# Layer 0 of a two-layer graph attention: maxima by halves of both tiles in turn, float32r turns for the preparation, and new orders for even and odd steps

### What does this kernel compute?

```python
def L0(x1, x2, v, adj):               # x1 = x, N = 2048, 8 heads of 32
    q = x1.reshape(n, 8, -1).transpose(1, 0, 2) * SCALE
    k = x2.reshape(n, 8, -1).transpose(1, 0, 2)
    vv = v.reshape(n, 8, -1).transpose(1, 0, 2)
    scores = jnp.einsum('hnd,hmd->hnm', q, k)
    scores = jnp.where(adj > 0, scores, NEG_FILL)
    attn = jax.nn.softmax(scores, axis=-1)
    return jnp.einsum('hnm,hmd->hnd', attn, vv).transpose(1, 0, 2).reshape(n, -1)

def L1(h, adj, W):
    Wh = h @ W.T
    norms = jnp.linalg.norm(Wh, axis=1, keepdims=True)
    sim = Wh @ Wh.T / (norms * norms.T + EPS)
    mask = (adj > 0) | jnp.eye(N, dtype=bool)
    alpha = jax.nn.softmax(jnp.where(mask, sim, -jnp.inf), axis=1)
    return alpha @ Wh

x = layernorm(x + L0(x, x2, v, adj))
out = layernorm(x + L1(x, adj, W))
```

### What does the change do?

Score units of a step are counted by halves: unit c is tile c % 2 and half c // 2 (before: tile c // 2, half c % 2), so that the maxima go first half of tile 0, first half of tile 1, second half of tile 0, second half of tile 1. The preparation's turns, and those of the first head, run in float32r with a float32r copy of the identity, and stand in odd steps. Each of three engines has one order for even and one for odd steps, and the copies are shared out anew: 15 in eight steps are VectorE's (before: 19).

```diff
-    PREP_STEPS = {1: (0, 1), 2: (11, 12)}
-    PREP_STEPS.update({h: (FIRST_STEP[h] - NB + 2, FIRST_STEP[h] - NB + 4) for h in range(3, HEADS)})
+    PREP_STEPS = {1: (0, 1), 2: (11, 13)}
+    PREP_STEPS.update({h: (FIRST_STEP[h] - NB + 3, FIRST_STEP[h] - NB + 5) for h in range(3, HEADS)})
...
+    PE_ORDER = ("V0 V1 V2 V3 T0 T1 S12 S13 T2 T3 T4 F T5 T6 T7 S20 S21",
+                "V0 V1 V2 V3 T0 T1 S12 T2 P T3 T4 S13 T5 T6 T7 S20 S21")
+    ACT_ORDER = ("O0 C0 C1 C2 C3 C4 C5 C6 E0 C7 E1",
+                 "C0 C1 C2 C3 C4 C5 E0 C6 E1 C7")
+    DVE_ORDER = ("C1 M0 M1 M2 M3 F0 C5 C6 C7",
+                 "C1 M0 M1 M2 P0 M3 C5 C6 C7")
...
     def units_of(k):
-        u = [("qk", k + 1, 2), ("qk", k + 1, 3)]
-        if k % 2 == 0:
-            u.append(("fin", k))
-        if k in PREPS:
-            u.append(("prep", k))
-        u += [("qk", k + 2, 0), ("qk", k + 2, 1)]
+        u = []
+        for op in PE_ORDER[k % 2].split():
+            if op[0] == "S":
+                u.append(("qk", k + int(op[1]), int(op[2])))
+            elif op == "F" and k % 2 == 0:
+                u.append(("fin", k))
+            elif op == "P" and k in PREPS:
+                u.append(("prep", k))
...
-    PE_ORDER = "V0 V1 V2 V3 S12 T0 T1 T2 S13 T3 T4 F T5 P S20 T6 T7 S21"
-    ACT_ORDER = "C0 C1 O0 C2 C3 C4 C5 E0 C6 C7 E1"
-    DVE_ORDER = "M0 M1 C1 M2 M3 F0 P0 C5 C6 C7"
-    DVE_UNITS = [(6, 7), (5, 6, 7), (6, 7), (6, 7), (5, 7), (5, 6, 7), (5, 6), (1, 6, 7)]
+    DVE_UNITS = [(5, 6), (6, 7), (5, 6), (6, 7), (7,), (6, 7), (6, 7), (5, 7)]
...
             def prep(i, slot, n, made):
                 take_unit(n)
                 pe.wait_ge(parts_made, made)
                 for t in range(8):
-                    mm = pe.transpose(score_ps[:, slot, t * P:(t + 1) * P],
-                                      parts[i][:, t, :, :].bitcast(F32).rearrange("p a b -> p (a b)"), ident[:])
+                    mm = pe.transpose(score_ps[:, slot, t * P:(t + 1) * P].bitcast(F32R),
+                                      parts[i][:, t, :, :].rearrange("p a b -> p (a b)"), ident_r[:])
...
             def scores(s, c, slot, n):
-                b, t = head_of(s) % 2, tile_of(s) + c // NCH
+                b, t = head_of(s) % 2, tile_of(s) + c % QT
...
-                    c0 = (c % NCH) * CH + i * 512
+                    c0 = (c // QT) * CH + i * 512
...
             def mask_scores(s, c):
-                i, h = c // NCH, c % NCH
+                i, h = c % QT, c // QT
...
                 if h:
-                    dve.wait_ge(unit_emptied, n)
+                    dve.wait_ge(unit_emptied, unit("qk", s, i)[1] + 1)
```

More of the change, by code:

```diff
@@ L191, in build @@
             w_raw = sb0("w_raw", [P, KT, D])
+            ident_r = sb0("ident_r", [P, P], F32R)
             with ExitStack() as masking:
@@ L463, in _ @@
             for t in range(NT):
-                sp.wait_ge(unit_emptied, unit("qk", STEPS - NB + t // QT, (t % QT) * NCH + 1)[1] + 1)
+                sp.wait_ge(unit_emptied, unit("qk", STEPS - NB + t // QT, QT + t % QT)[1] + 1)
                 sp.dma_start(mask[:, t, :], mask_dram[:, t * P:(t + 1) * P], transpose=True).then_inc(mask_turned[t // CT], 16)
@@ L522, in _ @@
             pool.wait_ge(const_made, 1)
+            nc.gpsimd.tensor_copy(ident_r[:], ident[:]).then_inc(const_made, 1)
             nc.gpsimd.memset(sum_cols[:], 0.0).then_inc(const_step, 1)
@@ L590, in turn_first @@
                 for t in range(8):
-                    mm = pe.transpose(banks[t // 4][:, (t % 4) * P:(t % 4 + 1) * P],
-                                      dst[:, t, :, :].bitcast(F32).rearrange("p a b -> p (a b)"), ident[:])
+                    mm = pe.transpose(banks[t // 4][:, (t % 4) * P:(t % 4 + 1) * P].bitcast(F32R),
+                                      dst[:, t, :, :].rearrange("p a b -> p (a b)"), ident_r[:])
                 mm.then_inc(first_filled, 1)
@@ L609, in scores @@
                     pe.wait_ge(first_q, 1)
-                elif s == 0 and c == 1:
+                elif s == 0 and c == QT:
                     pe.wait_ge(first_k, 3)
-                elif head_of(s) == 0 and t == NT // 2 and c == 0:
+                elif head_of(s) == 0 and tile_of(s) == NT // 2 and c == 0:
                     pe.wait_ge(far_q, 2)
@@ L670, in prepare @@
                         prep(i, *unit("prep", k), (h - 1) * 4 + i * 2 + 2)
-                for op in PE_ORDER.split():
+                for op in PE_ORDER[k % 2].split():
                     kind, args = op[0], [int(a) for a in op[1:]]
@@ L688, in pv_body @@
                 mm.then_inc(pv_done, 1)
-            pe.wait_ge(const_made, 5)
+            pe.wait_ge(const_made, 6)
             for i in range(WARM):
@@ L701, in _ @@
             pe.wait_ge(far_lo, 1)
+            pe.wait_ge(first_k, 3)
             turn_first(3, turn_banks)
@@ L890, in step @@
             def step(k):
-                for op in ACT_ORDER.split():
+                for op in ACT_ORDER[k % 2].split():
                     kind, i = op[0], int(op[1])
@@ L897, in step @@
                     elif kind == "E" and k + 1 < STEPS:
-                        exp_tile(unit("qk", k + 1, 2 * i + 1)[1], k + 1, i)
+                        exp_tile(unit("qk", k + 1, QT + i)[1], k + 1, i)
             def step0():
@@ L905, in step0 @@
                         i = (u - 5) // 2
-                        exp_tile(unit("qk", 1, 2 * i + 1)[1], 1, i)
+                        exp_tile(unit("qk", 1, QT + i)[1], 1, i)
             def first_his():
@@ L931, in _ @@
             for i in range(QT):
-                exp_tile(unit("qk", 0, 2 * i + 1)[1], 0, i)
+                exp_tile(unit("qk", 0, QT + i)[1], 0, i)
             step0()
@@ L938, in root_var @@
                 if c == 0:
-                    act.wait_ge(const_made, 5)
+                    act.wait_ge(const_made, 6)
                 nc.scalar.activation(rstd[:, c * CT:(c + 1) * CT], mean_var[:, c * CT:(c + 1) * CT, 1], ACT.Ln,
@@ L1116, in step @@
             def step(k):
-                for op in DVE_ORDER.split():
+                for op in DVE_ORDER[k % 2].split():
                     kind, i = op[0], int(op[1])
                     if kind == "M" and k + 1 < STEPS:
-                        if head_of(k + 1) == 0 and i % 2 == 0 and tile_of(k + 1) + i // 2 in DVE_MASKS:
-                            make_mask(tile_of(k + 1) + i // 2)
+                        if head_of(k + 1) == 0 and i < QT and tile_of(k + 1) + i in DVE_MASKS:
+                            make_mask(tile_of(k + 1) + i)
                         mask_scores(k + 1, i)
@@ L1138, in _ @@
                     make_mask(s * QT + i)
-                    mask_scores(s, 2 * i)
-                    mask_scores(s, 2 * i + 1)
+                    mask_scores(s, i)
+                for i in range(QT):
+                    mask_scores(s, QT + i)
             prep(0)
```

### Where does the old version spend its time?

How to read it: one execution, slowest core, us unless ns; L and a number is a source line. 1 busy time by engine, 2 the same in 40 slices (tenths; PEclk the granted TensorE clock), 3 DMA queues, 4 the chain that set the end, 5 groups by cost and what they waited for, 6 DMA issues and landing times. The chain is left out here.

```text
span 761.7 us, 16162 instructions
## 1 busy us (share of the span) xinstructions
PE 715.7 (94%) x6120; PEld 568.6 (75%) x6120; DVE 622.0 (82%) x1091; ACT 565.8 (74%) x860; POOL 165.9 (22%) x203
## 2 busy tenths in 40 slices
PE   6789999999999999999999999999977999989895
PEld 5558777777787787777777777777646998979785
DVE  4978998988989889899988988989455768767666
ACT  4659998898899899889899988988659745425111
POOL 3039971101101100110110000025561221212221
PEclk9989999999999999999999999999998999999999
DMA  9983417502430350270242032665200000000000
GB/s 274 302 210 119 159 59 195 96 16 57 140 69 6 84 163 15 57 194 15 57 120 62 2 70 50 145 127 122 46 1 0 1 1 28 1 28 2 1 28 29
DMA packets 97372, 60.03 MB, mean 79 GB/s; under 512 B 85264, under 2 KB 89616, under 8 KB 95248
## 3 DMA queue, kind: packets, MB, share of 16 engines
q1 hardware_dynamic: 95232, 58.73, 30.2%
q10 hardware_dynamic: 2064, 0.26, 0.3%
HBM read 25.43 MB, written 10.49 MB: 47 GB/s over the span
## 5 line engine op out<-in xcount | busy, mean ns | idle before, releaser
L638 PE MATMUL turn_ps<-ident,prob 128*128 128x128 f32 x2048 | 260.0, 273 | 0.1
L874 ACT ACTIVATE prob<-prob,neg_max 128x2048 f32<-128x2048 f32 x128 | 257.6, 2021 | 1.2 <-DVE neg_max L1069 1.2
L638 PEld LDWEIGHTS turn_ps<-ident,prob 128*128 128x128 f32 x2048 | 236.4, 141 | 26.5 <-issue 0.6
L882 ACT COPY pt<-turn_ps 128x512 f32<-128x512 f32 x360 | 193.8, 603 | 63.5 <-PE turn_ps L638 62.2
L618 PE MATMUL score_ps<-k_hl,q_hl 128*128 128x512 f32 x512 | 185.7, 445 | 12.1 <-DVE neg_max L1069 6.8
L1069 DVE CUSTOM_DVE_ANT_0 prob<-score_ps,mask,neg_max 128x1024 f32<-128x1024 f32 x128 | 164.3, 1284 | 32.0 <-PE score_ps L618 18.4
L1069 DVE CUSTOM_DVE_ANT_0 prob<-score_ps,mask 128x1024 f32<-128x1024 f32 x128 | 155.7, 1216 | 3.1 <-PE score_ps L618 2.8
L686 PE MATMUL o_ps<-pt,raw_v 128*32 128x256 f32 x2048 | 125.9, 386 | 0.3 <-DVE pt L1096 0.3
L618 PEld LDWEIGHTS score_ps<-k_hl,q_hl 128*128 128x128 f32 x512 | 77.8, 192 | 46.4 <-DVE neg_max L1069 34.8
L1096 DVE COPY pt<-turn_ps 128x512 f32<-128x512 f32 x152 | 98.6, 684 | 15.9 <-PE turn_ps L638 13.2
L686 PEld LDWEIGHTS o_ps<-pt,raw_v 128*32 128x32 f32 x2048 | 60.3, 110 | 57.6 <-issue 25.5
(11 more groups left out here) (124 smaller groups left out, 591.2 us busy)
## 6 DMA issues: line engine op xcount, KB each, us to landing
adj_in<-in_adj SPq DMA_DIRECT2D x12, 1024.0 KB, 6.6
mask_kept<-mask SPq DMA_DIRECT2D x16, 512.0 KB, 5.0
q_hl<-stage SPq DMA_DIRECT2D x56, 128.0 KB, 2.3
k_hl<-stage SPq DMA_DIRECT2D x56, 128.0 KB, 2.4
attn<-in_adj SPq DMA_DIRECT2D x4, 1024.0 KB, 9.2
raw_q<-in_x SPq DMA_DIRECT2D x8, 256.0 KB, 5.8
raw_v<-in_v SPq DMA_DIRECT2D x8, 256.0 KB, 3.4
x_raw<-in_x SPq DMA_DIRECT2D x1, 2048.0 KB, 9.7
```

Source lines behind the costliest of these rows:

```text
L638: mm = pe.transpose(turn_ps[bank_of(s, u)][:, j * P:(j + 1) * P], prob[:, (s % 2) * QT + i, (g * TG + j) * P:(g * TG + j + 1) * P], ident[:])
L874: nc.scalar.activation(prob[:, slot, :], prob[:, slot, :], ACT.Exp, bias=neg_max[:, r, 1:2], scale=-1.0, accum_out=row_sum[:, r:r + 1]).th ...
L882: nc.scalar.copy(pt[:, g * TG:(g + 1) * TG, i * P:(i + 1) * P], turn_ps[bank_of(s, u)][:].rearrange("p (a b) -> p a b", a=TG)).then_inc(ac ...
```

### What were the times without the change?

| | |
|---|---|
| median of 3 runs | 762.99 us |
| profiled execution, its own time | 763.5 us |
| its span in the trace | 761.7 us |
| TensorE matmul busy | 715.7 us, 94% |
| VectorE busy | 622.0 us, 82% |
| ScalarE busy | 565.8 us, 74% |
| GpSimd busy | 165.9 us, 22% |
| granted TensorE clock, mean | 0.985 |

### Faster or slower?

Change in run time: -0.29%.

The new kernel takes 761.50 us (median of 11 runs, 758.74 to 763.29) against 763.59 us before (11 runs, 762.28 to 764.78): a ratio of 0.9971, interval 0.9958 to 0.9985. It is faster, by 2 us and not by the 16 us that were forecast. The profiled execution has a span of 761.5 us, against 761.7 us before; that of the new kernel is the slowest of its eleven (763.29 us). The granted clock is 1.00 in the stretch from 176 to 476 us of both.

What follows compares the result with a forecast made beforehand. TensorE (about 7.35 us) and ScalarE (7.4 us) were to bound layer 0's 8.0 us step, leaving at most 0.6 us; 0.26 us was taken over some 62 steps, 16 us, giving 747 us, range 735 to 761.

Steps and rivals of the forecast that it cites:

- the 16 us that were forecast: Total gain: 0.26 us a step in layer 0 over some 62 steps, giving 747 us.
- The step that failed: Layer 0, TensorE: weight loads for scores stand still 19.1 us in 300 us, 0.51 us a step; the rest is work.
- the larger part: Layer 0, TensorE: score weight loads stand still behind a maximum, 15.2 us of the 19.1 us.
- the sum's 0.51 us a step: Layer 0, TensorE: standstill of score weight loads behind maxima and the output's fold, 19.1 us in 300 us.
- the smaller part: Layer 0, TensorE: score weight loads stand still behind the fold of the output, 3.9 us of the 19.1 us.
- 0.8 us more to empty a slot: Layer 0: third score unit after two turned groups gives VectorE some 0.8 us more to empty the slot.
- The guess for float32r: Layer 0 preparation: ten turns, 10.8 us, cheaper by half in float32r, 0.15 us a step.
- 7.4 and 6.7 us of work a step: Layer 0: ScalarE rises from 7.1 to 7.4 us with half a copy more; VectorE falls from 7.2 to about 6.7.
- a floor at ScalarE: Layer 0: ScalarE, like TensorE, has a floor near 7.4 us, so at most 0.6 us a step can be had.
- The 7.3 us that VectorE lost: Layer 0: second half's wait for the first half's own minimum, 7.3 us, goes with maxima of both tiles in turn.
- The forecast's route to a slower kernel: Layer 0: exponential 1.25 us later; TensorE's fourth turned group waits for a bank, 0.6 us a step, about 770 us; slower 0.12.
- no change within 1 us: Layer 1 and the start: stay as they were, within 1 us.

### Why was the prediction wrong?

**The step that failed** was the first: that weight loads for scores, idle for 0.51 us a step behind VectorE, were time in which TensorE stood still. Of the larger part, 15.2 us in 300 us behind a maximum, nearly all was not. In the kernel before, the third score unit follows the output products (timeline; start, duration):

```profile
310.88 1.93 PE L686 MATMUL o_ps<-pt,raw_v 128*32 128x256 f32 x32
...
312.74 0.30 PEld L618 LDWEIGHTS score_ps<-k_hl,q_hl 128*128 128x128 f32 x2 [0.41 <-DVE neg_max L1069]
312.74 0.73 PE L618 MATMUL score_ps<-k_hl,q_hl 128*128 128x512 f32 x2
```

In the kernel after, turned groups follow them, and wait for nobody:

```profile
310.08 1.93 PE L693 MATMUL o_ps<-pt,raw_v 128*32 128x256 f32 x32
...
311.94 0.86 PEld L645 LDWEIGHTS turn_ps<-ident,prob 128*128 128x128 f32 x8 [0.41 <-issue]
311.94 1.09 PE L645 MATMUL turn_ps<-ident,prob 128*128 128x128 f32 x8
```

The next instruction starts 1.86 us after the output products do in both, and in each of steps 5 to 59, with the same 0.41 us of idle weight load: 37 times ahead of scores before, 38 times ahead of turned groups after, 15.2 and 15.6 us. TensorE was no sooner free where it had nothing to wait for; only the name beside the gap changed. So the remark beside the profile before, that TensorE's stalls show better in the idle time of its weight loads, does not hold for this gap. With the third scores moved behind two turned groups in the kernel before, and nothing else changed, odd steps without a preparation (bare ones, from here on; a step lasts from one start of the output products to the next) went from 7.44 to 7.36 us, not to 7.0, and the kernel became 1.1% slower. So the sum's 0.51 us a step was at most 0.08 us in a bare odd step. Something real lay only in the smaller part, the 3.9 us behind the fold, in even steps with a preparation of the kernel before:

```profile
179.71 1.08 PE L599 MATMUL score_ps<-ident,parts 128*128 128x128 f32 x8
180.92 0.73 PE L618 MATMUL score_ps<-k_hl,q_hl 128*128 128x512 f32 x2
```

The scores start 1.21 us after the preparation's turns, in all eleven of these steps, and 0.79 us after them in the one odd step with a preparation, where no fold stands ahead. A preparation lengthened an even step by 1.23 us (9.17 against 7.94 us).

The Trainium skill (Perfetto Trace Analysis, Identifying the Most-Contended Engine) says that matmul occupancy is a poor measure of how close TensorE is to its limit, and advises to look at the arithmetic done and the share of weight loads instead. Here that share was 231.8 of 300 us before, 77%, and 229.3 us after; it left room on paper for nearly a quarter, while the bare odd step moved by less than 0.1 us in every kernel tried. The measurement decides: in this loop an idle weight load behind a long group of output products was not spare time.

**The main cause of the measured 2 us** is that bare odd steps had nothing to give to these orders, that only steps with a preparation had, and that the move of the third scores made a new wait in even ones. These numbers show it. Bare odd steps took 7.44 us before and 7.43 after, and 7.36 to 7.46 us in the other five kernels. A pair of steps with a preparation typically fell from 16.58 us (9.17 and 7.41) to 16.17 (8.08 and 8.09), a pair without rose from 15.4 to 15.5. And with the third scores put back straight after the output products in even steps alone, the kernel took 755.39 us, a ratio to the kernel before of 0.9879 instead of 0.9971. That one line of the change cost about 6 us, 5.7 of them in the loop (475.68 against 469.94 us from step 4 to 63). So the direction of the forecast came from the preparations, a small term of its sum, and not from the wait that it was built on. In the profiled executions the loop won 3.75 us, and the start and what follows the loop gave back 2.2 and 1.35 us. No run had the maxima by halves, or the new shares of the copies, by themselves; what each does alone is not shown.

**The chain that closes the even step** was not seen. The prediction said that the later place gives VectorE 0.8 us more to empty a slot. The later place was real, but VectorE did not need the time; it needed the scores. In the new kernel they are ready 3.64 us after the step's start, then come two maxima of 1.21 us each, the fold's 1.30 us, 0.06 us, and 0.66 us for the last score unit, which takes the fold's slot: 8.08 us, the measured step. VectorE's wait for scores in 300 us grew from 12.3 to 40.6 us. With the scores back in front, in even steps alone, the even step is 7.85 us, close to TensorE's own work there, 7.42 us and 0.44 us for the output's turns.

**The preparation**: that it gains by leaving the steps with a fold and by float32r was right in direction. The guess for float32r, half of 10.8 us in 300 us or 0.5 us a preparation, was too large: it measured 0.2 us (the step took 8.30 us in float32 and 8.09 in float32r). Moving it to odd steps alone, with the old orders, gave nothing (765.45 against 764.23 us, the odd step with a preparation at 8.53 us); with the new orders and float32 it took 8.30 us. Which part of the new orders makes this difference, no run shows by itself.

**ScalarE and VectorE** were put at 7.4 and 6.7 us of work a step. Their busy time came near: 280.6 and 256.5 us of the 300, over 38.5 steps 7.3 and 6.7 us. But a floor at ScalarE did not bind: it was busy 267.1 us before, 280.6 after, and 284.4 us in the faster kernel with the third scores in front. The 7.3 us that VectorE lost between the first half of a tile and the second did go: of its 40.8 us idle ahead of second halves, 40.6 were for scores. The forecast's route to a slower kernel, a turned group that waits for a bank, did not show: within this stretch no matmul waited for ScalarE.

**The start and layer 1** were put at no change within 1 us. The start lost 2.2 us in the profiled executions, in three parts. The copy of the second preparation in step 1, which waits for a DMA, began 1.6 us later; the output products came 1.2 us later after it (3.63 us against 2.43 us), as two score units instead of one stood between, at a granted clock of 0.50; and from there to step 4 0.6 us were won back (17.23 against 17.80 us). The 1.2 us belong to the new order: four traces of kernels with it have 3.63 us, three with the old one 2.28 to 2.43 us. The landing does not: the copy began at 42.0 to 44.0 us with the new orders and at 42.3 to 43.3 us with the old ones. With float32 turns in the loop's preparation and the new orders it began at 42.35 us, as in the kernel before, and step 4 at 62.91 us, 0.4 us later. From the last output products of layer 0 to the end the four traces with the new orders took 220.1 to 221.1 us and the three with the old ones 218.5 to 219.8 us; what makes this difference stays open. No run took the start or layer 1 by itself.

### What carries over to other kernels?

An idle weight load is a stall only if the engine's next start comes later for it: compare the distance between starts with and without the wait, in steps of the same kind, before counting its idle time as a gain. When work on the tightest engine is moved behind other work, follow what it feeds through the other engines to the instruction that closes the step; here 0.85 us of delay at the front of the chain came back at its end as 0.2 us in every even step. Where a loop has steps of two kinds, reckon each kind by itself, since their limits differ.

### What did the runs show of the hardware?

Two things were not expected. After the 32 narrow output products the next weight load began only 0.41 us after the last of theirs had ended, and 1.86 us after the first product began, whichever instruction came next and whether or not it had a semaphore to wait for; so in each of steps 5 to 59, before and after the change. And eight turns of 128x128 in float32r were only some 0.2 us cheaper than in float32 (0.72 us from start to next start, against 0.87 us, with 0.09 us more in the four turns ahead), far from half.
